# A wait for TensorE in the middle of GpSimd's scatters and gathers of a graph attention kernel

## The chip, the cores and the metric

The kernel runs on one core of a Trainium2 chip. The metric is the time of one execution in device microseconds. Three runs of the kernel before took 3598.97, 3616.77 and 3631.56 us; the median, 3616.77 us, is the time that the change is measured against.

## The reference

One layer of graph attention over N = 6250 nodes and E = 106250 edges (50000 random pairs in both directions and a loop at each node), with D = 128 channels in H = 8 heads of 16, and then a residual sum and a layer norm:

```python
q = (x @ q_w.T + q_b).reshape(n, HEADS, HEAD_DIM)
k = (x @ k_w.T + k_b).reshape(n, HEADS, HEAD_DIM)
v = (x @ v_w.T + v_b).reshape(n, HEADS, HEAD_DIM)
row, col = (edge_index[0], edge_index[1])
scores = jnp.einsum('ehd,ehd->eh', q[row], k[col]) / jnp.sqrt(jnp.float32(HEAD_DIM))
scores = scores + edge_emb @ eb_w.T + eb_b
seg_max = jax.ops.segment_max(scores, row, num_segments=n)
exp_scores = jnp.exp(scores - seg_max[row])
seg_sum = jax.ops.segment_sum(exp_scores, row, num_segments=n)
attn = exp_scores / (seg_sum[row] + 1e-10)
out = jax.ops.segment_sum(attn[..., None] * v[col], row, num_segments=n)
return out.reshape(n, HIDDEN) @ out_w.T + out_b      # then layernorm(x + this)
```

## The kernel before

After some preparation two stages take most of the time.

**Ranking** (`rank`, L540) walks over the edges in 104 steps (SI) of G = 8 tiles of 128 edges and gives every edge a slot in a list sorted by node. In a step TensorE runs `count_up` (L709 to L712), `same` (L724), `turn_edges` (L695), `biases` (L737, L739) and then, for the step before, `slots` (L751 to L756; the last transpose, L756, raises `slots_ready`). On even steps it then turns a bucket of node rows (L763), and on odd steps it projects them to q, k and v (L767), for which ScalarE must first have copied them (`keep_x`, L822, the end of ScalarE's odd step). ScalarE's copy of the biases (L841) comes ahead of its eight squares for a later step (L796 to L807) and L822. VectorE works on the slots two steps back: `pick` and `place` (L882 to L905) turn them into row numbers (`rows_ready`). GpSimd's step is eight indirect DMAs (L678), which scatter the records of one tile each to the sorted list. Records and row numbers lie in four buffers, so VectorE may fill those of step s once the scatters of step s - 4 are done.

**Attention** (`attend`, L961) walks over the sorted list in 110 steps (ST) of eight tiles. GpSimd's step is eight indirect DMAs (L1071), which gather the k and v rows of one tile each into one of four buffers. It waits for the records and for `weighted >= s - 3`, which says that VectorE's `weigh` of step s - 4 (L1316) is done with that buffer. In a step TensorE takes the q rows of the next step (`q_rows`, L1100, 24 matmuls), spreads rows (L1086), turns the scores of its own step and the maxima of the step before (`turn_scores`, L1115 and L1117, which raises `turned`), sums the weighted values of three steps back (`sums`, L1132) and turns keys (L1150 to L1155). VectorE's step is the products (L1287, L1292, L1296), then a wait for `turned`, `relative` and two scans (L1300 to L1310), the adds of four steps back (L1278) around `weigh` of two steps back, and the resets (L1322 to L1344).

Both walks are unrolled in groups of four (`in_fours`, L521): in a step (k, v) the step's number is s = 4k + v, and `until(k, v, 4)` holds in the first four steps.

Of the kernel before, what the change touches and what calls it, by code (L numbers as in the profile page):

```python
# [38 lines left out]
G = 8  # L39
EC = E // P  # L40
REST = E - EC * P
SI = -(-(EC + 1) // (2 * G)) * 2
# [21 lines left out]
def build(nc, x, src, dst, edge, q_w, q_b, k_w, k_b, v_w, v_b, out_w, out_b, eb_w, eb_b, out):  # L64
# [7 lines left out]
    with ExitStack() as keep:  # L72
# [17 lines left out]
        with ExitStack() as queries:  # L90
            q3 = queries.enter_context(nc.sbuf_tensor("q3", [P, B, 3, D], BF16))
            with ExitStack() as ranks:
                rsb = lambda name, shape, dt: ranks.enter_context(nc.sbuf_tensor(name, shape, dt))
                r = {
                    "meta": rsb("meta", [P, CI, 3], I32),
                    "lo": rsb("lo", [P, CI], BF16), "hi": rsb("hi", [P, CI], BF16),
                    "neg_lo": rsb("neg_lo", [P, CI], F32),
                    "start_a": rsb("start_a", [P, BC], BF16), "start_r": rsb("start_r", [P, BC], BF16),
                }
                constants(nc, c, r, acc, src, dst, q_w, q_b, k_w, k_b, v_w, v_b, out_w, out_b, eb_w, eb_b)  # L100
                cnt = rsb("cnt", [P, BC], F32)
                prepare(nc, c, r, cnt, rec_dram, merge_dram, lo_dram)
                tables(nc, c, r, cnt)
                rank(nc, c, r, q3, edge, x, kv_dram, rec_dram, lo_dram)
            attend(nc, c, q3, acc, kv_dram, rec_dram, piece_dram, ends_dram)
# [415 lines left out]
def in_fours(eng, step, steps, spare=4):  # L521

    whole = (steps - spare) // 4
    for k in range(2):
        for v in range(4):
            step(k, v)
    with eng.Fori(2, whole) as k:
        for v in range(4):
            step(k, v)
    for s in range(4 * whole, steps):  # L530
        step(s // 4, s % 4)
# [8 lines left out]
def rank(nc, c, r, q3, edge, x, kv_dram, rec_dram, lo_dram):  # L540
# [9 lines left out]
    fixed = lambda k: isinstance(k, int)  # L550
    until = lambda k, v, n: fixed(k) and 4 * k + v < n
    last = lambda k, v: fixed(k) and 4 * k + v == SI - 1
    bucket = lambda k, v: 2 * k + v // 2
    among = lambda b: not isinstance(b, int) or 0 <= b < B
    with ExitStack() as ctx:
# [43 lines left out]
        next_ready, next_a_kept, next_r_kept, slots_ready = map(  # L599
            sem, ("next_ready", "next_a_kept", "next_r_kept", "slots_ready"))  # L600
# [69 lines left out]
        @block.gpsimd  # L670
        def _(pool):
            def step(k, v):
                s = 4 * k + v
                pool.wait_ge(rows_ready, s + 1)
                pool.wait_ge(meta_kept, s + 1)
                pool.sem_inc(c["carrier"], 1)
                for t in range(G):
                    pool.indirect_dma_start(rec_dram[:, :], bass.IndirectOffsetOnAxis(ap=row[:, v, t:t + 1], axis=0),  # L678
                                            record[:, v, t, :], None).then_inc(scattered[v], 16)

            in_fours(pool, step, SI, 8)
            for v in range(4):
                pool.wait_ge(scattered[v], 16 * G * (SI // 4))
# [277 lines left out]
def attend(nc, c, q3, acc, kv_dram, rec_dram, piece_dram, ends_dram):  # L961
# [7 lines left out]
    fixed = lambda k: isinstance(k, int)  # L969
    inside = lambda k, v: not fixed(k) or 0 <= 4 * k + v < ST  # L970
    until = lambda k, v, n: fixed(k) and 4 * k + v < n
# [12 lines left out]
    with ExitStack() as ctx:  # L984
# [38 lines left out]
        q_ready, prod_ready, dot_ready, score_ready, turned, run_ready, max_ready, rel_ready = map(  # L1023
            sem, ("q_ready", "prod_ready", "dot_ready", "score_ready", "turned", "run_ready", "max_ready", "rel_ready"))
# [4 lines left out]
        @block.sync  # L1029
        def _(sp):  # L1030
            def load(k, v):
                s = 4 * k + v
                if not until(k, v, 4):
                    sp.wait_ge(score_ready, s - 3)
                    sp.sem_inc(c["carrier"], 1)
                    sp.wait_ge(kv_in[v], 16 * G * k)
                    sp.sem_inc(c["carrier"], 1)
                sp.dma_start(rec[:, v], rec_dram[ds(s * (G * P), G * P), :].rearrange("(p t) w -> p t w", t=G)
                             ).then_inc(rec_in[v], 16)

            def store_ends(k, v):
                s, u = 4 * k + v, v % 2
                sp.wait_ge(ends_kept, s + 1)
                sp.dma_start(ends_dram[:, ds(s * G, G), :].rearrange("h t w -> t h w"), ends[:, u, :]).then_inc(ends_out[u], 16)

            def store_pieces(k, v):
                s, u = 4 * k + v, v % 2
                sp.wait_ge(piece_kept, NB * (s + 1))
                sp.dma_start(piece_dram[ds(s * G, G), :].rearrange("(a t) w -> a t w", a=1), piece[:, u]
                             ).then_inc(pieces_out[u], 16)  # L1050

            def step(k, v):
                for d, each in ((4, load), (-1, store_ends), (-4, store_pieces)):
                    if inside(*off(k, v, d)):
                        each(*off(k, v, d))

            whole_run(sp, step)
            for u in range(2):
                sp.wait_ge(pieces_out[u], 16 * (ST // 2))
                sp.wait_ge(ends_out[u], 16 * (ST // 2))  # L1060

        @block.gpsimd
        def _(pool):
            def step(k, v):
                s = 4 * k + v
                if not until(k, v, 4):
                    pool.wait_ge(weighted, s - 3)
                pool.wait_ge(rec_in[v], 16 * (k + 1))
                pool.sem_inc(c["carrier"], 1)
                for t in range(G):  # L1070
                    pool.indirect_dma_start(kv[:, v, t, :], None, kv_dram[:, :],  # L1071
                                            bass.IndirectOffsetOnAxis(ap=rec[:, v, t, H + 2:H + 3], axis=0)
                                            ).then_inc(kv_in[v], 16)

            in_fours(pool, step, ST)
# [722 lines left out]
```

## Time and profile before

| | |
|---|---|
| median of three runs | 3616.77 us |
| the profiled execution, its own time | 3614.61 us |
| its span, from the first to the last instruction | 3612.9 us |
| mean granted TensorE clock | 0.694 |
| TensorE matmul busy | 1975.9 us (55%) |
| GpSimd busy | 1755.9 us (49%) |
| ScalarE busy | 1643.6 us (45%) |
| VectorE busy | 1629.2 us (45%) |

No engine is busy for much more than half of the span, so the time is a loop of waits and not one engine's work. PE is TensorE's matmuls, PEld its weight loads, DVE VectorE, ACT ScalarE, POOL GpSimd. For a group of instructions the profile gives their busy time, the mean duration, and the idle time of the engine just ahead of them with what ended it; "issue" is idle time in which the engine waited for nothing that the profile shows, and "remote" is a release that it can't put down to an instruction.

### The profile page before, as it was taken

The numbers are of one execution on the slowest core, as the hardware profiler recorded it, in microseconds if no ns is written. First come the engines' busy times: TensorE is split into PE (matmuls) and PEld (weight loads), VectorE is DVE, ScalarE is ACT, GpSimd is POOL, SyncE is SP. The second block draws the span as 40 slices with busy tenths as digits, with TensorE's granted clock in tenths as the row PEclk, the third lists the DMA queues.
The fourth block names the chain that finished last, engine by engine and source line by source line (L and its number), as shares of the span: only waits on it lengthen the run. The fifth ranks groups of instructions, "written<-read, shape, count | busy, mean of one in ns | idle before, by whom it ended". The sixth has DMA issues, their size and how long they took to land. (4 is left out here: it accounts for less than half of the span.)

```text
span 3612.9 us, 58146 instructions
## 1 busy us (share of the span) xinstructions
PE 1975.9 (55%) x14649; PEld 1519.8 (42%) x14650; DVE 1629.2 (45%) x4834; ACT 1643.6 (45%) x3682; POOL 1755.9 (49%) x1799
## 2 busy tenths in 40 slices
PE   5666665655556655564356545544555555555624
PEld 4554444444445444443244434433334443434413
DVE  6433333333333333333256555555555555555685
ACT  9864454544455544443244433434434433334413
POOL 1045455555555455555555445455444444555454
PEclk9977777777777777776567666666666666666655
DMA  3022122222222222211222223222222222222412
GB/s 137 30 81 61 57 72 63 63 63 63 61 65 63 73 64 63 64 54 30 75 76 71 69 71 79 69 74 74 67 73 69 69 71 73 74 74 73 63 43 83
DMA packets 161592, 245.56 MB, mean 68 GB/s; under 512 B 44655, under 2 KB 104989, under 8 KB 161275
## 3 DMA queue, kind: packets, MB, share of 16 engines
q0 software_dynamic: 70528, 133.75, 14.2%
q1 hardware_dynamic: 84502, 107.97, 10.4%
q10 hardware_dynamic: 6509, 3.20, 0.3%
q8 instruction: 25, 0.41, 0.0%
q14 instruction: 28, 0.23, 0.0%
HBM read 216.08 MB, written 28.70 MB: 68 GB/s over the span
## 5 line engine op out<-in xcount | busy, mean ns | idle before, releaser
L1071 POOL DMA_INDIRECT attend_kv<-kv_rows,attend_rec x880 | 846.7, 962 | 855.9 <-DVE attend_wv L1316 591.8
L678 POOL DMA_INDIRECT sorted_records<-rank_record,rank_row x832 | 800.1, 962 | 761.0 <-DVE rank_row L905 517.9
L1100 PE MATMUL attend_q_ps<-q,attend_hot_t 128*128 x2640 | 327.7, 244 | 306.6 <-issue 301.0
L1132 PE MATMUL attend_sum_ps<-attend_wv,attend_hot 128*128 128x136 f32 x1760 | 355.6, 370 | 215.6 <-issue 157.4
L1198 ACT ACTIVATE attend_off<-attend_lo_ps,attend_neg_row 128x512 bf16<-128x512 f32 x220 | 150.3, 683 | 603.3 <-remote 570.5
L1132 PEld LDWEIGHTS attend_sum_ps<-attend_wv,attend_hot 128*128 128x128 f32 x1760 | 320.8, 267 | 244.2 <-issue 242.4
L1100 PEld LDWEIGHTS attend_q_ps<-q,attend_hot_t 128*128 128x128 bf16 x2640 | 222.7, 105 | 384.8 <-issue 344.6
L882 DVE COPY rank_record<-meta 128x24 int32 (+1 forms) x104 | 19.5, 187 | 766.0 <-remote 613.0
L739 PE MATMUL rank_bias_ps<-rank_edges_t,w_eb 128*64 128x128 f32 x1664 | 244.2, 299 | 45.6 <-issue 44.9
L796 ACT ACTIVATE rank_off<-iota_r,neg_lo 128x128 bf16<-128x128 bf16 x832 | 255.4, 396 | 13.9 <-DVE rank_record L943 13.8
L1278 DVE TENSOR_TENSOR acc<-attend_sum_ps,acc 128x136 f32 x880 | 221.4, 296 | 79.1 <-remote 46.4
L1086 PE MATMUL attend_lo_ps<-identb,attend_row_b 128*128 128x128 bf16 x880 | 116.4, 261 | 255.5 <-issue 125.5
L1322 DVE TENSOR_TENSOR attend_reset<-attend_key_t 64x127 f32<-64x127 f32 x110 | 30.8, 280 | 490.1 <-ACT attend_key_t L1190 362.8
L1287 DVE TENSOR_TENSOR attend_prod<-attend_q_ps,attend_kv 128x512 f32<-128x512 f32 x220 | 142.8, 686 | 221.2 <-remote 195.4
L1215 ACT CAST attend_hot<-attend_hot_b 128x1024 f32<-128x1024 bf16 x110 | 225.4, 2049 | 31.8 <-PE attend_sum_ps L1132 15.5
L739 PEld LDWEIGHTS rank_bias_ps<-rank_edges_t,w_eb 128*64 128x64 f32 x1664 | 203.0, 150 | 80.0 <-issue 79.3
L767 PE MATMUL rank_project_ps<-w_kvq,rank_x_t 128*128 128x256 f32 x100 | 61.0, 714 | 303.8 <-ACT rank_x_t L822 205.9
L866 DVE TENSOR_TENSOR rank_before<-rank_same_ps,below 128x512 bf16<-128x512 f32 x208 | 135.8, 687 | 202.1 <-remote 99.2
L837 ACT CAST rank_next_a<-rank_next_ps 128x468 bf16<-128x468 f32 x104 | 56.8, 546 | 318.2 <-remote 151.3
L1086 PEld LDWEIGHTS attend_lo_ps<-identb,attend_row_b 128*128 128x128 bf16 x880 | 76.4, 117 | 286.1 <-issue 206.8
L815 ACT COPY rank_edges_t<-rank_edge_ps 128x512 f32<-128x512 f32 x208 | 114.8, 590 | 145.0 <-remote 116.4
L712 PE MATMUL rank_next_ps<-rank_hot_hi,rank_hot_lo 128*128 128x416 bf16 (+3 forms) x832 | 163.1, 357 | 17.9 <-issue 17.6
(273 smaller groups left out, 4374.5 us busy)
## 6 DMA issues: line engine op xcount, KB each, us to landing
rank_edges<-in_edge_attr SPq DMA_DIRECT2D x103, 512.0 KB
rank_lo_rows<-lo_by_tile SPq DMA_DIRECT2D x104, 256.0 KB
attend_kv<-kv_rows,attend_rec POOLq DMA_INDIRECT x880
sorted_records<-rank_record,rank_row POOLq DMA_INDIRECT x832
sorted_records<-prepare_blank POOLq DMA_DIRECT2D x8, 888.0 KB, 11.1
attend_rec<-sorted_records SPq DMA_DIRECT2D x110, 64.0 KB
merge_rows<-prepare_zero POOLq DMA_DIRECT2D x2, 1800.0 KB, 23.3
kv_rows<-rank_kv_out SPq DMA_DIRECT2D x49, 64.0 KB
```

The source lines that it names most:

```text
L678: pool.indirect_dma_start(rec_dram[:, :], bass.IndirectOffsetOnAxis(ap=row[:, v, t:t + 1], axis=0), record[:, v, t, :], None).then_inc(sca ...
L712: mm = pe.matmul(table[:, t + 1:, :], hot_lo[:, u, t, :], bcast(hot_hi[:, v, t, :], 1, G - t), start=False, stop=(t == G - 1))
L739: mm = pe.matmul(o, c["w_eb"][:, t, :], edges_t[:, u, t, :], start=False, stop=(t == G - 1))
L796: ins = act.activation(off2[:, t, :], c["iota_r"][:], ACT.Square, bias=r["neg_lo"][:, ds(s * G + t, 1)])
L1071: pool.indirect_dma_start(kv[:, v, t, :], None, kv_dram[:, :], bass.IndirectOffsetOnAxis(ap=rec[:, v, t, H + 2:H + 3], axis=0)).then_inc(k ...
L1086: mm = pe.matmul(lo_ps[:, t, :], row_b[:, v, 4 * q + t:4 * q + t + 1].broadcast_to([P, P]), c["identb"][:], start=True, stop=True)
L1100: mm = pe.matmul(q_ps[:, q, t, :], hot_t[:, u, 4 * q + t, :], q3[:, ds(bucket[4 * q + t], 1), part, :], start=(part == 0), stop=(part == 2))
L1132: mm = pe.matmul(sum_ps[:, bank, i * W:(i + 1) * W], hot[:, u, t, :], wv[:, v % 4, t, :], start=True, stop=True)
L1198: act.activation(off2[:, q], lo_ps[:], ACT.Square, bias=neg_row[:, 0:1]).then_inc(squared, 1)
L1215: act.copy(hot[:, u], hot_b[:].rearrange("p n t -> p t n")).then_inc(hot_ready, 1)
L1278: dve.tensor_tensor(a, sum_ps[:, b, i * W:(i + 1) * W], a, ALU.add).then_inc(summed, 1)
L1287: dve.tensor_tensor(prod[:, q], q_ps[:, q], kv[:, v, 4 * q:4 * q + 4, 0:D], ALU.mult).then_inc(prod_ready, 1)
```

## The change

In the fifth of its eight DMAs of a step, GpSimd now waits for TensorE. In ranking that is `slots_ready >= s + 3`, which says that `slots` of step s + 2 is done; steps 4 to 101 have it (98 steps). In attention it is `turned >= s - 1`, which says that `turn_scores` of step s - 2 is done; steps 4 to 109 have it (106 steps). Each wait adds one carrier increment. Nothing else is added, removed or moved to another engine.

```diff
@@ rank
+    inside = lambda k, v, n: not fixed(k) or 4 * k + v + n <= SI
...
                 pool.sem_inc(c["carrier"], 1)
                 for t in range(G):
+                    if t == G // 2 and not until(k, v, 4) and inside(k, v, 3):
+                        pool.wait_ge(slots_ready, s + 3)
+                        pool.sem_inc(c["carrier"], 1)
                     pool.indirect_dma_start(rec_dram[:, :], bass.IndirectOffsetOnAxis(ap=row[:, v, t:t + 1], axis=0),
                                             record[:, v, t, :], None).then_inc(scattered[v], 16)
@@ attend
                 pool.sem_inc(c["carrier"], 1)
                 for t in range(G):
+                    if t == G // 2 and not until(k, v, 4):
+                        pool.wait_ge(turned, s - 1)
+                        pool.sem_inc(c["carrier"], 1)
                     pool.indirect_dma_start(kv[:, v, t, :], None, kv_dram[:, :],
                                             bass.IndirectOffsetOnAxis(ap=rec[:, v, t, H + 2:H + 3], axis=0)
                                             ).then_inc(kv_in[v], 16)
```

The program of GpSimd in ranking, two steps ahead of the loop, before (`sorted_records` is the sorted list, `rank_record` and `rank_row` the records and their row numbers; what a row waits for stands in brackets):

```order
L678 DMA sorted_records<-rank_record,rank_row 113664x16 [waits rank_rows_ready,rank_meta_kept]
L678 DMA sorted_records<-rank_record,rank_row 113664x16 x7
L678 DMA sorted_records<-rank_record,rank_row 113664x16 [waits rank_rows_ready,rank_meta_kept]
L678 DMA sorted_records<-rank_record,rank_row 113664x16 x7
L678 DMA sorted_records<-rank_record,rank_row 113664x16 [waits rank_rows_ready,rank_meta_kept]
```

and the same place with the change:

```order
L682 DMA sorted_records<-rank_record,rank_row 113664x16 [waits rank_rows_ready,rank_meta_kept]
L682 DMA sorted_records<-rank_record,rank_row 113664x16 x3
L682 DMA sorted_records<-rank_record,rank_row 113664x16 [waits rank_slots_ready]
L682 DMA sorted_records<-rank_record,rank_row 113664x16 x3
L682 DMA sorted_records<-rank_record,rank_row 113664x16 [waits rank_rows_ready,rank_meta_kept]
L682 DMA sorted_records<-rank_record,rank_row 113664x16 x3
L682 DMA sorted_records<-rank_record,rank_row 113664x16 [waits rank_slots_ready]
L682 DMA sorted_records<-rank_record,rank_row 113664x16 x3
```

No DMA has moved; the fifth of each eight now has a wait of its own, and the four behind it come out next to the first four of the step that follows.

## Rows read from the trace of the kernel before

**Rows 1.** Costliest groups of the page: busy, mean ns, idle time before and its releaser.

```profile
L1071 POOL DMA_INDIRECT attend_kv<-kv_rows,attend_rec x880 | 846.7, 962 | 855.9 <-DVE attend_wv L1316 591.8
L678 POOL DMA_INDIRECT sorted_records<-rank_record,rank_row x832 | 800.1, 962 | 761.0 <-DVE rank_row L905 517.9
```

**Rows 2.** Waits in ranking, 330 to 1580 us: total, times, longest.

```profile
DVE rank_record L882 <- remote: 510.4, 54, 17.8
...
PE rank_project_ps L767 <- ACT rank_x_t L822: 174.4, 25, 10.3
```

**Rows 3.** GpSimd in time, ranking: start, duration, instruction, idle before it and its end.

```profile
815.35 0.96 POOL L678 DMA_INDIRECT sorted_records<-rank_record,rank_row  x1 [5.71 <-DVE rank_row L905]
...
824.20 0.96 POOL L678 DMA_INDIRECT sorted_records<-rank_record,rank_row  x1 [0.30 <-issue]
830.89 0.96 POOL L678 DMA_INDIRECT sorted_records<-rank_record,rank_row  x1 [5.73 <-DVE rank_row L905]
```

**Rows 4.** Stretches: length, busy (count) of PE, PEld, DVE, ACT, POOL; granted clock, DMA, GB/s.

```profile
815.35:820.35 5.00, 5.00 (x41) 4.43 (x39) 2.77 (x7) 1.62 (x3) 3.84 (x4) 0.78 0.19 39
820.35:826.80 6.45, 1.86 (x27) 1.20 (x26) 0.00 (x0) 0.00 (x0) 3.84 (x4) 0.81 0.36 122
...
904.29:909.29 5.00, 3.73 (x13) 2.46 (x14) 0.00 (x0) 1.62 (x5) 3.84 (x4) 0.50 0.02 5
909.29:915.70 6.41, 4.68 (x54) 3.96 (x53) 2.87 (x7) 1.26 (x3) 3.85 (x4) 0.97 0.03 6
915.70:920.08 4.38, 4.38 (x38) 3.38 (x35) 3.53 (x13) 4.38 (x12) 0.00 (x1) 0.61 0.63 185
3227.67:3232.67 5.00, 4.79 (x40) 3.92 (x40) 4.79 (x15) 3.29 (x6) 3.79 (x4) 1.00 0.28 80
3232.67:3250.80 18.13, 3.84 (x16) 1.59 (x16) 3.28 (x10) 2.19 (x7) 11.44 (x12) 0.54 0.37 98
3250.80:3259.83 9.03, 8.27 (x64) 7.24 (x64) 8.62 (x28) 7.59 (x18) 0.00 (x1) 0.78 0.03 8
```

**Rows 5.** TensorE in time, behind the burst in ranking.

```profile
826.80 0.47 PE L763 MATMUL rank_project_ps<-ident,rank_x_rows 128*128 128x128 f32 x1 [0.44 <-issue]
```

**Rows 6.** VectorE in time, the chain of row numbers ahead of that burst.

```profile
811.69 0.18 DVE L882 COPY rank_record<-meta 128x24 int32 x1 [9.19 <-remote]
...
814.35 0.17 DVE L905 TENSOR_TENSOR rank_row<-rank_within,rank_group 128x8 int32<-128x8 int32 x1
```

**Rows 7.** The loops of ranking and of attention; columns as in rows 4.

```profile
310.43:1554.53 1244.10, 746.78 (x6007) 558.42 (x6006) 420.45 (x1344) 621.34 (x1386) 646.18 (x673) 0.73 0.23 64
...
1842.45:3332.04 1489.59, 782.74 (x5376) 607.52 (x5374) 794.69 (x2398) 604.13 (x1338) 736.55 (x768) 0.66 0.27 72
```

**Rows 8.** GpSimd in time, attention: two steps back to back.

```profile
3227.67 0.95 POOL L1071 DMA_INDIRECT attend_kv<-kv_rows,attend_rec  x1 [10.35 <-DVE attend_wv L1316]
...
3242.79 0.95 POOL L1071 DMA_INDIRECT attend_kv<-kv_rows,attend_rec  x1 [0.30 <-issue]
...
3246.55 0.95 POOL L1071 DMA_INDIRECT attend_kv<-kv_rows,attend_rec  x1 [0.30 <-issue]
3259.83 0.95 POOL L1071 DMA_INDIRECT attend_kv<-kv_rows,attend_rec  x1 [12.33 <-DVE attend_wv L1316]
```

**Rows 9.** TensorE in time, the last turn of scores behind those two steps.

```profile
3250.86 0.36 PE L1117 MATMUL attend_seg_ps<-ident,attend_seg_max 64*128 64x64 f32 x1
```

**Rows 10.** VectorE in time, behind the burst that began at 904.29.

```profile
916.42 0.18 DVE L882 COPY rank_record<-meta 128x24 int32 x1 [2.96 <-PE rank_slot_ps L756]
```

**Rows 11.** ScalarE in time, from the biases to the turned node rows.

```profile
806.29 0.26 ACT L841 COPY rank_bias_t<-rank_bias_ps 64x128 f32<-64x128 f32 x1 [3.51 <-remote]
...
811.73 0.25 ACT L822 COPY rank_x_t<-rank_project_ps 128x128 f32<-128x128 f32 x1
```

**Rows 12.** VectorE weighing beside a burst of gathers, and the next gather.

```profile
2610.18 1.22 DVE L1316 TENSOR_TENSOR attend_wv<-attend_kv,attend_wv 128x1024 f32<-128x1024 f32 x1
...
2611.30 0.95 POOL L1071 DMA_INDIRECT attend_kv<-kv_rows,attend_rec  x1 [0.30 <-issue]
```

## The prediction

> **What bounds the kernel now.** I read the page's costliest groups first. GpSimd's two groups of indirect DMAs lead, and most of the idle time ahead of them ends with VectorE: the row numbers in ranking, `weigh` in attention [rows 1]. The waits of ranking say what VectorE itself waits for: L882, its first instruction on finished slots, sits idle 510.4 us behind "remote", which by the program is TensorE's `slots` [rows 2]. So in ranking TensorE holds VectorE, VectorE holds GpSimd, and the question is what holds TensorE.
>
> GpSimd's timeline and a table of stretches answer it. A step's eight scatters go out back to back, 0.96 us each and 1.26 us from start to start, so a burst takes 815.35 to 825.16, that is 9.81 us [rows 3]. In the first 5 us of it TensorE runs 41 matmuls; in the next 6.45 us it runs 27 and is busy 1.86 us [rows 4]. Those 27 lie one or two to the microsecond towards the end, with idle time that the profile calls "issue", and the usual pace comes back with L763 at 826.80, 1.64 us after the last scatter [rows 5]. That idle time is TensorE waiting for nothing in the program. My reading, which these rows suggest and don't prove, is that instructions reach TensorE slowly while GpSimd issues indirect DMAs, and that TensorE first lives on a store of them. The burst at 904.29 supports it: there TensorE was itself waiting at first (13 matmuls in 5 us), and in the next 6.41 us it ran 54, at a time when the other burst starved it [rows 4].
>
> So a step of ranking is a ring: slots done, VectorE's chain L882 to L905 of 2.83 us (811.69 to 814.52), 0.83 us until the first scatter at 815.35, the burst of 9.81, and 1.64 until TensorE is back [rows 3, 5, 6]; that makes 15.1, and 815.35 to 830.89 is 15.54 [rows 3]. Some bursts lie closer; over the loop 672 scatters (84 steps) start in 1244.10 us, so 14.81 us a step, with 6007 / 84 = 71 matmuls [rows 7].
>
> In attention the bursts come in pairs: sixteen gathers run from 3227.67 to 3247.50 without a gap, and the next pair starts at 3259.83 [rows 8]. TensorE runs 40 matmuls in the first 5 us, 16 in the next 18.13 and 64 in the 9.03 after that [rows 4]. It is back at its pace with L1117 at 3250.86, 3.4 us after the last gather [rows 8, 9]. Over the loop it is 1489.59 us for 768 gathers (96 steps), so 15.52 a step, with 5376 / 96 = 56 matmuls [rows 7].
>
> **The change part by part.** The eight DMAs of a step stay; only when they go out changes. The wait and its increment cost GpSimd at most what the start of a burst costs it, 0.83 us against the 0.30 between two DMAs [rows 3, 6]; that is 0.53 x 204 = 108 us if each were on the path, and nothing if the wait is met early. GpSimd is busy 646.18 of 1244.10 us in ranking and 736.55 of 1489.59 in attention [rows 7], so I count it only where GpSimd's release is on the ring, as 0.83 there. What is queued behind the wait is the second half of the burst and the first half of the next. Who needs those: VectorE, which reuses a record buffer four steps later, and in attention its products two steps later (TensorE by `score_ready` behind them). A half burst is 3 x 1.26 + 0.96 = 4.7 us, within a step, so I count nothing for them.
>
> Ranking. The fifth scatter of step s waits for slots of step s + 2, which by now come about two steps after that burst starts; so it waits in all 98 steps, and GpSimd settles half a step and two steps behind TensorE. Row numbers of step s + 1 are then long there. The ring becomes: slots of s + 2 done, 0.83 us, eight scatters (four of s, four of s + 1) in 9.81 us, next wait. VectorE's 2.83 us fall off the ring, since they run beside the burst. The burst starts when TensorE begins a step and not at its middle, so TensorE has its store to work from and the dripping falls on the step's end. How long TensorE then needs from the burst's start: the burst at 904.29 found TensorE near the start of a step, and its slots were done by 916.42, that is 12.1 us on [rows 4, 10]. Lower end: 0.83 + 12.1 = 12.9 us. Upper end: TensorE comes back only as late as in attention, 0.83 + 9.81 + 3.4 = 14.0. I take 13.4, about the middle. Gain: (14.81 - 13.4) x 98 = 138 us; between 79 and 187.
>
> Attention. The fifth gather of step s waits for the turned scores of s - 2. For the first burst of a pair these are there by now: the pair starts on a `weigh` that follows them on VectorE. For the second they are not: its fifth gather went out at 3242.79, and L1117 ended at 3251.22, 8.4 us later [rows 8, 9]. So the wait breaks the pair. If the ring settles as in ranking it is: turned scores, 0.83 us (taken from ranking), eight gathers (7 x 1.26 + 0.95 = 9.8), 3.4 us until TensorE is back, 14.0 in all, and what is then left of its step. Of 56 matmuls it runs 6 in the 0.83 us (64 in 9.03 us is 7.1 per us), 40 in the burst's first 5 us, and some 7 in the 8.2 us after (16 in 18.13 us) [rows 4]; 3 are left, or 9 if the 0.83 us go to waiting: 0.4 to 1.3 us. That is 14.4 to 15.3, and I take 14.8. Gain: (15.52 - 14.8) x 106 = 76 us; at best, with no matmul left, 14.0 (161 us); at worst 15.5 (nothing).
>
> Sum: 3614.6 (the profiled execution) - 138 - 76 = 3401, say 3400 us; that execution lies 2 us under the median of the runs, which I neglect. Both best ends: 3614.6 - 187 - 161 = 3267.
>
> **The rivals.** *Only one stage gains.* The two rest on different evidence: ranking on a burst that shows the case, attention on a ring that has to settle in another order. Ranking alone gives 3614.6 - 138 = 3477, attention alone 3539.
>
> *The starving goes with each DMA.* If every indirect DMA costs TensorE a fixed time wherever it lies, the same 1,712 DMAs cost the same, and the time stays at 3614. The counts speak for it as far as they are the same in both kernels; the two bursts of ranking speak against it, with 27 and 54 matmuls beside the same four scatters [rows 4].
>
> *Slower.* On odd steps of ranking TensorE must project node rows that ScalarE copies last: L822 starts 5.44 us after L841 [rows 11], and L767 has waited for it 25 times, 174.4 us in all [rows 2]. With the change the burst starts right at the slots, so TensorE would sit out its first 5 us. If the store doesn't help it then, TensorE starts at the burst's fifth microsecond and drips until 0.83 + 9.81 + 1.64 = 12.3, and then still has 64 matmuls, at 38 in 4.38 us [rows 4] 7.4 us: an odd step of 19.7. It decides from 2 x 14.81 - 13.4 = 16.2 on. With 13.4 for even steps the mean is 16.55, so + 1.74 x 98 = 170, and with attention's gain 3614.6 + 170 - 76 = 3709. Against it stands the same burst at 904.29, where TensorE idled first and then ran at its pace [rows 4].
>
> *A lock between VectorE and GpSimd.* With the change GpSimd's first four gathers start on `weigh`'s heels as now, but the second four, and the next first four, fall beside the next `weigh` too. If the two engines shut each other out there, each step would lose up to L1316's 1.22 us [rows 12]: 1.22 x 106 = 129 us, so 3401 + 129 = 3530. The one `weigh` that I found beside a burst shows nothing of it: 1.22 us, and the gather behind it after the usual 0.30 [rows 12]. The Trainium skill ("SBUF — State Buffer", section "SBUF: two separate sides") says that VectorE and GpSimd share one pair of ports, and that a VectorE operation with two SBUF inputs shuts out a GpSimd operation that reads SBUF for its whole duration, as does the other way round. By that rule the time would be 3530; the row at 2610.18 doesn't agree with it.
>
> **How the numbers follow.** Both stages gain 0.60 (around 3400); one stage alone 0.18 (3477 or 3539); the lock 0.03 (3530); no change 0.10 (3614); slower 0.09 (3709). About 1% is what a measurement of this kernel tells from no change. Faster by over 1% are the first three, 0.81; within 1% 0.10; slower 0.09. The range reaches from near both best ends, 3270, past the one-stage cases and the lock to 3560, and leaves out the last two cases. For the likeliest alone, the small ends of both gains (79 and 0) give 3536 and the large ones 3267.
>
> **What would show each step.** In ranking: scatters in runs of eight with the gap after the fourth of a step, released by L756; L882's idle time behind "remote" no longer the largest of its stage; about 13.4 us from gap to gap; TensorE's dripping near L751 to L753 again, but shorter. In attention: no runs of sixteen; some 14.8 us a step; L1100 no longer spread over 10 us. Wrong: runs of eight at the old period, which would mean that the number of DMAs counts and not their place; or odd steps of ranking near 19 us with L767 behind L822; or four gathers, a wait, and TensorE dripping in both halves.

## The result, and the profile after

The changed kernel takes 3243.44 us (median of ten runs, 3223.37 to 3270.15) against 3609.57 us for the kernel before (ten runs); the ratio is 0.8983, with an interval from 0.8951 to 0.9015. The profiled execution has a span of 3241.1 us. So the gain is 366 us where 214 were forecast, and the time lies below the range's lower end of 3270.

The page's groups that answer to [rows 1]:

```profile
L1078 POOL DMA_INDIRECT attend_kv<-kv_rows,attend_rec x880 | 870.4, 989 | 575.0 <-issue 273.5
L682 POOL DMA_INDIRECT sorted_records<-rank_record,rank_row x832 | 816.9, 982 | 628.7 <-PE rank_slot_ps L760 338.7
```

Line numbers have moved by 4 in ranking and by 7 in attention. In ranking most of GpSimd's idle time now ends with TensorE's last transpose of a step (L760) and only 54.4 us of it with VectorE; in attention the largest part is now "issue". The two stages, from the first scatter to the first gather and from there to the end of the last gather (columns as in [rows 4]):

```profile
195.63:1611.74 1416.11, 832.80 (x7308) 641.19 (x7308) 515.20 (x1638) 742.63 (x1661) 816.90 (x833) 0.74 0.23 67
1611.74:3047.56 1435.82, 924.36 (x6060) 729.33 (x6059) 892.35 (x2670) 671.50 (x1510) 870.40 (x880) 0.66 0.34 86
```

The same stretches of the kernel before:

```profile
196.05:1727.48 1531.43, 907.89 (x7308) 678.56 (x7308) 510.18 (x1638) 743.99 (x1661) 800.06 (x832) 0.73 0.22 62
1727.48:3420.55 1693.07, 886.28 (x6059) 688.11 (x6058) 886.76 (x2668) 678.68 (x1507) 846.74 (x880) 0.65 0.28 73
```

Ranking gains 115 us (forecast 138) and attention 257 us (forecast 76). Ranking's mean step is 1416.11 / 104 = 13.62 us and attention's 1435.82 / 110 = 13.05, where 13.4 and 14.8 were forecast.

In ranking the waits that answer to [rows 2]:

```profile
DVE rank_record L886 <- PE rank_slot_ps L760: 334.9, 81, 7.5
POOL sorted_records L682 <- PE rank_slot_ps L760: 301.6, 83, 4.7
...
PE rank_project_ps L771 <- ACT rank_x_t L826: 221.4, 41, 6.7
```

L886's idle time now ends mostly with the transpose itself and no longer with "remote". The scatters come as forecast, in runs of eight behind the wait, in steps of 14.42 us (698.43 to 712.85) and 12.96 us (to 725.81) by turns:

```profile
698.43 0.96 POOL L682 DMA_INDIRECT sorted_records<-rank_record,rank_row  x1 [3.00 <-PE rank_slot_ps L760]
...
712.85 0.96 POOL L682 DMA_INDIRECT sorted_records<-rank_record,rank_row  x1 [4.35 <-PE rank_slot_ps L760]
...
725.81 0.96 POOL L682 DMA_INDIRECT sorted_records<-rank_record,rank_row  x1 [2.98 <-PE rank_slot_ps L760]
```

In attention the pairs of [rows 8] are gone. Not all of the runs have eight gathers: 29 have eight, 29 eleven or twelve, and 67 four or five (the first run, of 32, is as before). Two stretches of GpSimd, first the end of a run of twelve and then a regular one:

```profile
2032.44 0.94 POOL L1078 DMA_INDIRECT attend_kv<-kv_rows,attend_rec  x1 [0.30 <-issue]
2037.16 0.95 POOL L1078 DMA_INDIRECT attend_kv<-kv_rows,attend_rec  x1 [3.78 <-remote]
...
2165.21 0.95 POOL L1078 DMA_INDIRECT attend_kv<-kv_rows,attend_rec  x1 [0.30 <-issue]
2168.03 0.95 POOL L1078 DMA_INDIRECT attend_kv<-kv_rows,attend_rec  x1 [1.88 <-remote]
...
2171.80 1.90 POOL L1078 DMA_INDIRECT attend_kv<-kv_rows,attend_rec  x1 [0.30 <-issue]
...
2177.76 0.94 POOL L1078 DMA_INDIRECT attend_kv<-kv_rows,attend_rec  x1 [0.31 <-issue]
2180.57 0.95 POOL L1078 DMA_INDIRECT attend_kv<-kv_rows,attend_rec  x1 [1.87 <-remote]
```

The gathers at 2168.03 and 2180.57 are each the fifth of a step, so a regular step takes 12.54 us. Behind the gathers that end at 2166.16 (four, and four more 1.41 us ahead of them) GpSimd sat idle 1.88 us for the turned scores. TensorE had turned them long before, and in the next step it did so again:

```profile
2162.64 0.37 PE L1124 MATMUL attend_seg_ps<-ident,attend_seg_max 64*128 64x64 f32 x1
...
2174.26 0.37 PE L1124 MATMUL attend_seg_ps<-ident,attend_seg_max 64*128 64x64 f32 x1
```

The first of these transposes ended at 2163.01 and GpSimd went on at 2168.03. With 0.83 us for the release [rows 3, 6] the signal came at 2167.2, some 4.2 us after the matmul and 1.05 us after the last gather; the trace's own record of that semaphore's update stands at 2167.24. The second transpose ended at 2174.63, and GpSimd went on at 2180.57, behind eight gathers in a row that ended at 2178.70; the update stands at 2179.78, so 1.08 us after a run of eight. Behind the run of twelve (2018.65 to 2033.38) it is 3.78 - 0.83 = 2.95 us, but there the transpose itself had started only at 2033.82, behind the run.

### The profile page after: what moved, and what is told of

Same layout as the page of the kernel before. It is cut to its first block and busy times, and to the rows that moved or that the text cites. A ratio compares the mean times of both kernels' runs of the same rounds, so it can differ in the third digit from the quotient of the medians.

```text
span 3241.1 us, 58442 instructions
## 1 busy us (share of the span) xinstructions
PE 1934.9 (60%) x14649; PEld 1520.2 (47%) x14650; DVE 1638.7 (51%) x4834; ACT 1634.1 (50%) x3682; POOL 1796.1 (55%) x1799
## 5 line engine op out<-in xcount | busy, mean ns | idle before, releaser
L1078 POOL DMA_INDIRECT attend_kv<-kv_rows,attend_rec x880 | 870.4, 989 | 575.0 <-issue 273.5
L682 POOL DMA_INDIRECT sorted_records<-rank_record,rank_row x832 | 816.9, 982 | 628.7 <-PE rank_slot_ps L760 338.7
L1139 PE MATMUL attend_sum_ps<-attend_wv,attend_hot 128*128 128x136 f32 x1760 | 383.3, 389 | 197.7 <-ACT attend_piece L1245 121.8
L1139 PEld LDWEIGHTS attend_sum_ps<-attend_wv,attend_hot 128*128 128x128 f32 x1760 | 341.5, 282 | 232.4 <-issue 228.7
L1107 PEld LDWEIGHTS attend_q_ps<-q,attend_hot_t 128*128 128x128 bf16 x2640 | 233.9, 109 | 270.1 <-issue 229.2
L886 DVE COPY rank_record<-meta 128x24 int32 (+1 forms) x104 | 18.5, 178 | 425.4 <-PE rank_slot_ps L760 361.1
L743 PE MATMUL rank_bias_ps<-rank_edges_t,w_eb 128*64 128x128 f32 x1664 | 208.9, 280 | 0.7 <-issue 0.7
L743 PEld LDWEIGHTS rank_bias_ps<-rank_edges_t,w_eb 128*64 128x64 f32 x1664 | 183.0, 139 | 19.8 <-issue 19.8
L845 ACT COPY rank_bias_t<-rank_bias_ps 64x128 f32<-64x128 f32 x104 | 27.1, 261 | 309.1 <-remote 277.1
L771 PEld LDWEIGHTS rank_project_ps<-w_kvq,rank_x_t 128*128 128x128 f32 x100 | 25.0, 310 | 287.3 <-ACT rank_x_t L826 287.3
```

The costliest lines, as they stand in the source:

```text
L743: mm = pe.matmul(o, c["w_eb"][:, t, :], edges_t[:, u, t, :], start=False, stop=(t == G - 1))
L1107: mm = pe.matmul(q_ps[:, q, t, :], hot_t[:, u, 4 * q + t, :], q3[:, ds(bucket[4 * q + t], 1), part, :], start=(part == 0), stop=(part == 2))
L1139: mm = pe.matmul(sum_ps[:, bank, i * W:(i + 1) * W], hot[:, u, t, :], wv[:, v % 4, t, :], start=True, stop=True)
```

## The experiments

All are timed beside the kernel before on the same chip (3610.5 to 3644.4 us, by chip). The stage columns are lengths of the same two stretches as above, divided by 104 and 110 steps.

| run | time, us | ratio (interval) | ranking | attention |
|---|---|---|---|---|
| before | 3609.57 | 1 | 14.73 | 15.39 |
| the change | 3243.44 | 0.8983 (0.8951 to 0.9015) | 13.62 | 13.05 |
| ranking alone | 3492.13 | 0.9675 (0.9622 to 0.9728) | 13.64 | 15.29 |
| attention alone | 3365.95 | 0.9329 (0.9279 to 0.9378) | 14.77 | 13.05 |
| wait ahead of the first DMA | 3254.88 | 0.9016 (0.8968 to 0.9064) | 13.69 | 13.12 |
| landing of the first four | 3204.64 | 0.8885 (0.8834 to 0.8937) | 13.47 | 12.85 |
| long clear | 3464.16 | 0.9496 (0.9454 to 0.9538) | 14.16 | 14.52 |
| short clear | 3652.57 | 1.0021 (0.9997 to 1.0045) | 15.02 | 15.66 |
| node rows early | 3227.93 | 0.8849 (0.8817 to 0.8882) | 13.19 | 13.35 |
| plain scatters | 3137.86 | 0.8600 (0.8563 to 0.8637) | 10.13 | 15.38 |
| node rows early, landing in attention | 3157.42 | 0.8752 (0.8729 to 0.8775) | 13.06 | 12.84 |
| node rows early, clear in attention | 3177.34 | 0.8809 (0.8783 to 0.8834) | 13.07 | 12.91 |
| plain gathers | 2817.48 | 0.7806 (0.7780 to 0.7832) | 14.64 | 8.24 |

**Each stage alone.** One of the two waits is left out.

> Only the wait in ranking. Theory (the two stages gain apart from each other, by what the first gather's start shows: 1727.48 us before, 1611.74 us after): ranking is worth 116 us, so about 3494 us, with attention as before in pairs of sixteen gathers. Rival (the gain of attention hangs on what ranking leaves behind, or the reverse): the two runs with one wait each don't add up to the 366 us of both.

> Only the wait in attention. Theory (stages apart): 366 - 116 = 250 us, so about 3360 us, attention at 13.0 us a step where it was 15.5. Rival: under 150 us alone, because the wait in ranking set up the order in which attention settles.

They gain 119 and 246 us, 365 in sum against 366 for both. The stages are apart, and the forecast's miss lies in attention.

**The wait's place in the step.** In both stages:

```diff
-                    if t == G // 2 and not until(k, v, 4):
+                    if t == 0 and not until(k, v, 4):
```

> Both waits stand ahead of the first DMA of a step and no longer ahead of the fifth. Theory (what counts is that a run of at most eight DMAs begins at TensorE's update and that TensorE's signals come out about 1.1 us behind the run): the ring is the same, so 3243 us within 60 us; ranking 13.7 us a step, attention 12.5 to 13.2. Rival (it is the halves that matter, a pause inside each step's eight): the bursts are whole again and most of the gain is lost, 3500 us or more.

The time is the same within the intervals, with whole bursts of eight (95 of the runs in attention). So it isn't the halves. What the two kernels share is that GpSimd waits for TensorE once a step and that the bursts hardly ever join to sixteen.

**A pause without TensorE.**

```diff
+                    if t == G // 2:
+                        pool.wait_ge(kv_in[v], 16 * (G * k + G // 2))      # scattered[v] in ranking
+                        pool.sem_inc(c["carrier"], 1)
```

> No wait for TensorE: ahead of the fifth DMA of a step GpSimd waits until the first four of the same step have landed, a pause of some 2 to 3 us that has nothing to do with TensorE. Theory (TensorE's signals and its next instructions come through whenever GpSimd pauses, and a run of four holds nothing back for long): faster than before, 3150 to 3350 us, with GpSimd at two runs of four and two pauses, 12.5 to 13.5 us a step. Rival (the runs have to be aligned with TensorE's steps): the pause only lengthens each burst, so no gain, or up to 2.5 us x 214 steps slower, 3610 to 4100 us.

It gains more than the change does. TensorE's update is thus not needed as such; a pause is. In attention GpSimd has itself become the bound, eight gathers at 1.25 us and one landing:

```profile
2163.79 0.95 POOL L1078 DMA_INDIRECT attend_kv<-kv_rows,attend_rec  x1 [0.30 <-issue]
2167.40 1.26 POOL L1078 DMA_INDIRECT attend_kv<-kv_rows,attend_rec  x1 [2.66 <-DMA attend_kv<-kv_rows,attend_rec]
```

**How long a pause.** In place of the landing GpSimd clears a scratch tile, of 1200 or of 128 floats a partition.

```diff
+                    if t == G // 2:
+                        pool.memset(idle[:], 0.0).then_inc(idled, 1)
```

> No wait for TensorE and none for a landing: ahead of the fifth DMA of a step GpSimd clears 128 x 1200 floats of a scratch tile (estimate from its clear of 128 x 3600 in 3.15 us: 1.05 us), so some 1.7 us lie between two halves. Theory (TensorE's signals come out about 1.07 us after the last DMA, so any pause longer than that will do, and the shorter it is, the less it costs GpSimd): GpSimd's step is 10.0 + 1.4 = 11.4 us, attention 11.4 to 12.0 us a step, ranking 12.5 to 13.4, together 2980 to 3150 us. Rival (GpSimd has to wait idle, or has to wait for data of its own; work on it holds TensorE like its DMAs): 3500 us or more.

> The same with a clear of 128 x 128 floats, 0.2 us, so some 0.8 us between the halves. Theory (the pause has to be longer than the 1.07 us after which the signals come): nothing gets through, bursts act as whole ones, 3550 to 3680 us. Rival (a break of any length will do, as the queue is emptied between two DMAs that are not adjacent): 2950 to 3150 us.

The long clear left 1.28 us between two DMAs, not the 1.7 expected, since one of the two gaps closed:

```profile
2155.02 0.95 POOL L1086 DMA_INDIRECT attend_kv<-kv_rows,attend_rec  x1 [0.30 <-issue]
2155.96 1.12 POOL L1085 MEMSET attend_idle<- 128x1200 f32 x1
2157.25 0.94 POOL L1086 DMA_INDIRECT attend_kv<-kv_rows,attend_rec  x1 [0.16 <-issue]
```

It gained 5% where 13 to 18% were expected, 3464 us, which lies between the theory's 3150 and the rival's 3500. The short one, with 0.38 us between two DMAs, gained nothing, as expected. So a pause just above 1.07 us is not enough: that part of the theory fell. The last run but one of the table clears 1900 floats:

> As the run with the landing wait, but the pause in attention is a clear of 128 x 1900 floats (estimate from 1.12 us for 1200: 1.77 us, so about 1.95 us between the halves). Theory (TensorE's first signal comes 1.2 to 1.5 us after a run of eight, so 1.95 us let it through, where 1.28 us did not): attention follows GpSimd at about 11.7 us a step, up to 12.6 if not all steps get through; 3030 to 3130 us. Rival (more has to come through in a pause than the signals, so the pause must be as long as the landing's 2.65 us): attention 13.5 us a step or more, 3230 us or more.

```profile
2108.39 1.70 POOL L1081 MEMSET attend_idle<- 128x1900 f32 x1
2110.25 0.95 POOL L1082 DMA_INDIRECT attend_kv<-kv_rows,attend_rec  x1 [0.16 <-issue]
```

It lies between the two theories: 12.91 us a step, above the 12.6 at most of the one and under the 13.5 of the other. GpSimd was busy through this pause, and the gain was nearly that of the wait for the landing, so it need not be idle. With the pause at 0.30, 0.38, 1.28, 1.86 and 2.66 us attention takes 15.39, 15.66, 14.52, 12.91 and 12.85 us a step (the second and third on a chip on which the kernel before takes 1% longer): from 0.38 on the gain grows with the pause, and at 2.66 GpSimd itself is full. What exactly gets through in a short pause stays open.

**Odd steps of ranking.** ScalarE's copy of the node rows is moved ahead of the biases and the squares, in the changed kernel.

```diff
+                if v % 2 == 1 and among(bucket(k, v)):
+                    keep_x(k, v)
                 act.wait_ge(bias_ready, s + 1)
...
                 if v % 2 == 1:
                     b = bucket(k, v)
-                    if among(b):
-                        keep_x(k, v)
```

> The changed kernel, and ScalarE copies the turned node rows (L826) ahead of the biases and of its eight squares and no longer behind them. Theory (odd steps of ranking take 14.4 us against 12.9 of even ones because TensorE waits 5.3 us for L826): odd steps come down to 12.9, so 1.5 x 49 = 73 us less, about 3170 us. Rival (another thing ends an odd step as late, TensorE's dripping beside the scatters): within 20 us of 3243.

Ranking came down by 0.43 us a step here and by 0.56 in the next run, which has the same ranking: 44 and 58 us of the 73 (1416.11 to 1372.11 and to 1358.25 us). The steps no longer alternate, but all take some 13.1 us, not 12.9. As a whole the run fell short: its ratio of 0.8849 lies between the theory's (3170 to 3609.57 us, 0.878) and the rival's (3223 us, 0.893), since attention, which was not touched, took 13.35 us a step for 13.05, with 36 runs of twelve gathers where the change has 24. Why it settled so in this run stays open, and so the stages are shown to be apart only to some 30 us. The next run adds the landing wait in attention, and is the fastest kernel of the study that computes the reference:

> The changed kernel with the node rows copied early in ranking, and in attention the wait for the landing of a step's own first four gathers in place of the wait for TensorE. Theory (the stages are apart): ranking 13.1 us a step, attention 12.7, bound by GpSimd itself (eight gathers at 1.25 and a pause of 2.65), 3120 to 3180 us and below every kernel so far that computes the result. Rival (TensorE's wait in ranking and a free pause in attention work against each other, or attention's order needs TensorE): 3230 us or more.

**What holds TensorE.** Plain DMAs of the same bytes from the same GpSimd queue take the place of the indirect ones, in the kernel before, first of the scatters and then of the gathers.

```diff
-                    pool.indirect_dma_start(rec_dram[:, :], bass.IndirectOffsetOnAxis(ap=row[:, v, t:t + 1], axis=0),
-                                            record[:, v, t, :], None).then_inc(scattered[v], 16)
+                    pool.dma_start(rec_dram[ds((s * G + t) * P, P), :], record[:, v, t, :]).then_inc(scattered[v], 16)
```

> The kernel before, with ranking's 832 indirect scatters as plain DMAs of the same records from the same GpSimd queue, to places in order of the edges; so the list isn't sorted, and attention works on a wrong order. Only the ranking stage is read. Theory (indirect DMAs on GpSimd hold TensorE, the bytes and the queue don't): a step of ranking falls from 14.8 us to what the other engines need, 9 to 11 us, and TensorE doesn't drip. Rival (any DMA that GpSimd issues, or the traffic of the records, holds TensorE): 13 us or more.

> The kernel before, with attention's 880 indirect gathers as plain DMAs of as many bytes from the same GpSimd queue, always of the first 1024 rows; so attention works on wrong rows. Only the attention stage is read. Theory (indirect DMAs hold TensorE): no pairs, no dripping, attention from 15.5 us a step down to 9 to 11.5 us, which is what the holding costs there. Rival (attention's order of waits makes the pairs, and they stay without the holding): 13 us or more.

Ranking falls to 10.13 us a step and attention to 8.24, below the expected 9. VectorE's waits with plain scatters, beside [rows 2]:

```profile
DVE rank_record L881 <- PE rank_slot_ps L755: 87.9, 85, 1.7
```

"Remote" is gone. A burst of eight plain gathers takes 4.31 us, and the next follows 8.36 us on, without a pair:

```profile
2103.13 4.31 POOL L1071 DMA_DIRECT2D attend_kv<-kv_rows  x8 [4.07 <-DVE attend_wv L1314]
2111.49 4.32 POOL L1071 DMA_DIRECT2D attend_kv<-kv_rows  x8 [4.05 <-DVE attend_wv L1314]
```

A plain burst takes 4.31 us, so it might only be too short to hold TensorE. The start of attention tells: there the first 32 gathers go out in one run in either kernel. In the kernel before (1727.48 to 1767.33):

```profile
1735.73 0.58 PE L1086 MATMUL attend_lo_ps<-identb,attend_row_b 128*128 128x128 bf16 x4
1757.86 0.69 ACT L1198 ACTIVATE attend_off<-attend_lo_ps,attend_neg_row 128x512 bf16<-128x512 f32 x1 [23.81 <-remote]
```

and with plain gathers:

```profile
1718.29 17.31 POOL L1071 DMA_DIRECT2D attend_kv<-kv_rows  x32 [9.32 <-DMA attend_rec<-sorted_records]
1729.34 3.45 PE L1098 MATMUL attend_q_ps<-q,attend_hot_t 128*128 x24 [0.60 <-issue]
```

In the first, ScalarE's L1198 went on 21.5 us after the matmuls whose output it reads had ended (1736.31). In the second, TensorE still runs 24 matmuls in 3.45 us, 11 us into the run. So it isn't the length of the run alone.

The indirect DMAs thus cost 4.6 us of a ranking step and 7.2 of an attention step in the kernel before; the queue and the bytes do not (the rows that are gathered are others, so the traffic isn't the same in every respect). Not all of the 7.2 can be holding: eight indirect gathers at 1.25 us take GpSimd itself 10.0 us a step, more than the 8.24, so at most 5.4 us are. The change got back 1.1 and 2.3 us.

## Why the prediction was wrong

*The step that failed* is attention's term: "3.4 us until TensorE is back, 14.0 in all, and what is then left of its step". The 3.4 us were measured behind a run of sixteen [rows 8, 9] and charged to a run of eight, where the signal came 1.08 us after the last gather. The delay grows with the run: by the trace's records of semaphore updates, TensorE's first update came, in the median, 3.1 us behind a run of sixteen gathers in the kernel before, and in the changed kernel 2.5 us behind a run of twelve and 1.25 behind one of eight. A nearer row stood in the prediction, ranking's 1.64 us behind eight scatters [rows 5]. The bound of 14.0 "with no matmul left" was no bound, since it held the same 3.4; that is why the range missed too.

The rest of the step, 0.4 to 1.3 us, failed as well. In the regular step TensorE had turned the scores at 2174.63, 4.1 us before the run ended, so nothing was left. That step consists of 10.67 us of gathers (2168.03 to 2178.70, one of them 1.90 us long) and 1.87 of waiting, 12.54 in all. With 1.08 for 3.4 the prediction's sum would give 12.1 to 13.0 us; that 12.54 lies in it is luck, as the rest was nothing and the gathers took 0.9 us more than 9.8.

*Attention's ring* itself was half right: the wait broke the pairs, at the second burst, and the run with attention alone shows it. But it settled in runs of eight only in part, and with the runs of twelve the mean step is 13.05.

*Ranking's term* held: 13.62 us a step for 13.4, 115 us for 138, in runs of eight that begin at the slots. That the mean came so near is in part luck, as the sum has one kind of step and the kernel two: an even one of 12.96, close to the lower end of 12.9, and an odd one of 14.42, above the upper end of 14.0. The prediction's slower rival named the place:

```profile
702.92 1.22 PE L771 MATMUL rank_project_ps<-w_kvq,rank_x_t 128*128 128x256 f32 x2 [5.31 <-ACT rank_x_t L826]
```

But its price, 19.7 us, was wrong; an odd step took 14.42, as TensorE ran at its pace once it had started, which the burst at 904.29 had shown. The runs with the copy moved gave 44 and 58 us.

*What bounds the kernel* was read half right. Indirect DMAs on GpSimd do hold TensorE, as the plain ones show. But "instructions reach TensorE slowly" is at best a part. In the kernel before, the slots whose row numbers led to the burst at 815.35 had been done long before VectorE started on them (L882 at 811.69 [rows 6]):

```profile
803.86 0.27 PE L756 MATMUL rank_slot_ps<-ident,rank_bias_t 64*128 64x64 f32 x1
812.04 1.22 PE L767 MATMUL rank_project_ps<-w_kvq,rank_x_t 128*128 128x256 f32 x2 [7.91 <-ACT rank_x_t L822]
```

L756 ended at 804.13, and its signal reached VectorE 7.56 us later. So what is late is TensorE's signals, too, and "remote" in [rows 2] was the sign of it: a release with no instruction that ends just before. The ring's "slots done, VectorE's chain L882 to L905 of 2.83 us" left this out. It did no harm to ranking's sum, as that was made from whole bursts, but the same reading would have shown that a long run holds even finished work.

*Of the other rivals*, one stage alone and no change are out. That "the starving goes with each DMA" is refuted by the pauses: the same 1,712 DMAs, 11% less time. The lock between VectorE and GpSimd exists after all, at a small price (below).

What TensorE and the indirect DMAs share, so that both its signals and its next instructions are held, no run here settles.

## What to carry to other kernels

Where GpSimd issues indirect DMAs in long unbroken runs, look for engines that wait for "remote" and go on one to three microseconds after a run ends: TensorE may have finished long ago. The word alone doesn't prove it; compare the end of the matmul with the time at which the engine that waits for it goes on. Then break the runs; a wait for their own landing did as well here as a wait for TensorE, and needs no alignment. When a delay that was measured behind a long run is charged to a short one, price it from the row whose run is as long, and give the bound the same care.

## What had not been expected

A finished matmul's signal can be late by microseconds: 4.2 us at 2162.64 in the changed kernel and 7.56 us at 803.86 in the kernel before, each until 1 to 2 us after a run of indirect DMAs had ended, and 21.5 us in the run of 32, which was then still going on.

Plain DMAs from GpSimd's queue cost it 0.54 us each, the indirect ones 0.96, and hold nothing that the profile shows. With plain gathers the clock granted in attention rose to 0.81 from 0.65:

```profile
1718.29:2625.23 906.94, 790.81 (x6042) 655.69 (x6043) 869.93 (x2662) 671.30 (x1504) 474.59 (x880) 0.81 0.45 135
```

The gather at 2171.80 took 1.90 us, twice the usual. `weigh` had started just ahead of it:

```profile
2171.66 1.22 DVE L1323 TENSOR_TENSOR attend_wv<-attend_kv,attend_wv 128x1024 f32<-128x1024 f32 x1
```

In [rows 12] it was the gather ahead of the one shown that started first, 0.13 us before `weigh`, and neither took longer:

```profile
2610.05 0.95 POOL L1071 DMA_INDIRECT attend_kv<-kv_rows,attend_rec  x1 [0.30 <-issue]
```

By the Trainium skill ("SBUF — State Buffer", section "SBUF: two separate sides") the one that starts first has the shared ports for its whole instruction, and the other waits. The first order agrees with this, and the prediction had set the rule aside on one row of the other order. In the other order the profile shows something else, and it decides: `weigh` started beside a gather that was under way and took its usual time, as all 110 of the changed kernel did (1.19 to 1.25 us). Over attention GpSimd's busy time rose by 23.7 us (846.7 to 870.4), or 0.2 us a step, not the 1.22 of the rival.
